# Self-attention steps: keys ahead of the scores, output product and residual ahead of the transposes

### Which function is being tuned?

```python
def self_attention(x, g, b, wq, wk, wv, wo, bo):      # x: (8, 256, 128)
    xn = layer_norm(x, g, b)
    q, k, v = xn @ wq, xn @ wk, xn @ wv               # 16 heads of 64
    sim = einsum('bhid,bhjd->bhij', q, k) * 64 ** -0.5
    out = einsum('bhij,bhjd->bhid', softmax(sim), v)
    return x + out.reshape(8, 256, 1024) @ wo + bo
```

### Which lines change?

In each step, on TensorE and in the same way on VectorE, the keys and their eviction move ahead of the scores and their maxima, and the output product and its residual move ahead of the transposes and their eviction. ScalarE's and GpSimd's queues are as before.

```diff
 # TensorE
             def slot(b, st):
                 T = b * STEPS + st
-                if T + 2 < steps:
-                    scores(T + 2)
                 use = key_of(s, b, st)
                 if use is not None:
                     pe.wait_ge(s["key_free"], use[0] * STEPS + use[1])
...
                     key(*use, 7)
+                if T + 2 < steps:
+                    scores(T + 2)
                 use = output_of(s, b, st)
...
                     value(*use, 6)
-                transposes(T)
-                if T == steps - 2:
-                    tail(1)
                 use = wo_of(s, b, st)
                 if use is not None:
                     pe.wait_ge(s["key_free"], min(b * STEPS + st + 7, steps))
                     project(*use)
+                transposes(T)
+                if T == steps - 2:
+                    tail(1)
 # VectorE
             def slot(b, st):
                 T = b * STEPS + st
-                if T + 2 < steps:
-                    maxima(T + 2)
                 use = key_of(s, b, st)
                 if use is not None:
                     key(*use, 7)
+                if T + 2 < steps:
+                    maxima(T + 2)
                 if T + 1 < steps:
                     inverse(T + 1)
...
-                turn(T)
                 use = wo_of(s, b, st)
                 if use is not None:
                     residual(*use)
+                turn(T)
```

### Where does the old version spend its time?

How to read it: one execution, slowest core, us unless ns; L and a number is a source line. 1 busy time by engine, 2 the same in 40 slices (tenths; PEclk the granted TensorE clock), 3 DMA queues, 4 the chain that set the end, 5 groups by cost and what they waited for, 6 DMA issues and landing times.

```text
span 2373.0 us, 36116 instructions
## 1 busy us (share of the span) xinstructions
PE 2168.3 (91%) x13420; PEld 1159.6 (49%) x13420; DVE 1942.8 (82%) x2255; ACT 1354.9 (57%) x2968; POOL 1434.7 (60%) x714
## 2 busy tenths in 40 slices
PE   8999999999988888888888898888887899999999
PEld 5666665575533333333333333333332466666557
DVE  6666657647699999999999999999999666665674
ACT  4555553434566766767677676767665455555333
POOL 3333322213488989989898988989897243334130
PEclk9999999999999999999999999999998899999999
DMA  3000001000200000000000000000000000000000
GB/s 131 1 1 1 1 18 40 1 1 0 93 13 1 1 4 5 14 1 1 3 5 14 1 1 1 7 3 1 1 1 14 1 1 1 1 1 1 0 1 18
DMA packets 9402, 24.17 MB, mean 10 GB/s; under 512 B 1360, under 2 KB 5808, under 8 KB 8208
## 3 DMA queue, kind: packets, MB, share of 16 engines
q1 hardware_dynamic: 9232, 21.87, 2.5%
HBM read 20.82 MB, written 1.05 MB: 9 GB/s over the span
## 4 chain that ended last, share of the span: by engine, by line
PE 49%; DVE 30%; issue 18%; ACT 2%; POOL 1%; DMA 0%; DVEq 0%; POOLq 0%
DVE ps L1311 14%; DVE arena L1316 8%; PE ps L385 6%; PE ps L368 5%; PE ps L396 5%; PE ps L409 5%; PE ps L688 4%; PE ps L1068 3%; PE ps L1000 3%; PE ps L416 2%; PE ps L373 2%; PE ps L663 2%; DVE arena L757 2%; PE ps L650 2%; DVE arena L759 2%
## 5 line engine op out<-in xcount | busy, mean ns | idle before, releaser
L1424 POOL TENSOR_TENSOR arena<-arena 128x1280 f32<-128x1280 f32 x256 | 757.9, 2965 | 119.5 <-DVE arena L1316 119.5
L1316 DVE TENSOR_TENSOR_SCAN arena<-arena,ps 128x640 f32<-128x640 f32 x512 | 761.3, 1487 | 17.7
L1068 PE MATMUL ps<-arena,rep 32*128 32x320 f32 x2048 | 420.1, 486 | 149.6 <-DVE arena L1316 140.1
L1239 ACT ACTIVATE arena<-ps 128x638 f32<-128x638 f32 x512 | 358.5, 700 | 296.7 <-PE ps L1060 283.5
L603 POOL TENSOR_TENSOR arena<-arena 128x1024 f32<-128x1024 f32 x128 | 242.3, 1893 | 413.4 <-DVE arena L522 413.4
L1060 PE MATMUL ps<-arena,rate 32*128 32x320 f32 x2048 | 420.1, 487 | 0.0
L1311 DVE TENSOR_TENSOR ps<-ps,arena 128x640 f32<-128x640 f32 x512 | 415.1, 811 | 3.7 <-PE ps L1068 3.5
L483 ACT ACTIVATE arena<-ps,arena 128x256 f32<-128x256 f32 x512 | 235.5, 473 | 258.3 <-DVE arena L516 258.3
L291 DVE COPY arena<-ps 128x512 f32<-128x512 f32 x436 | 288.4, 684 | 111.7 <-PE ps L409 75.0
L1068 PEld LDWEIGHTS ps<-arena,rep 32*128 32x128 f32 x2048 | 156.3, 185 | 416.6 <-DVE arena L1316 339.4
L288 ACT ACTIVATE arena<-ps 128x512 f32<-128x512 f32 (+2 forms) x380 | 200.6, 530 | 220.5 <-PE ps L668 74.6
(11 more groups left out here) (167 smaller groups left out, 3364.0 us busy)
## 6 DMA issues: line engine op xcount, KB each, us to landing
bq<-in_bq SPq DMA_DIRECT2D x5, 1024.0 KB, 7.3
bo<-in_bo SPq DMA_DIRECT2D x3, 1024.0 KB, 13.6
m<-in_mtaps SPq DMA_DIRECT2D x4, 512.0 KB, 6.4
resid<-in_x SPq DMA_DIRECT2D x4, 256.0 KB, 4.2
wk<-in_wk SPq DMA_DIRECT2D x2, 512.0 KB, 4.3
wv<-in_wv SPq DMA_DIRECT2D x2, 512.0 KB, 7.2
wo<-in_wo SPq DMA_DIRECT2D x2, 512.0 KB, 8.3
wf<-in_wf SPq DMA_DIRECT2D x2, 512.0 KB, 9.2
```

Source lines behind the costliest of these rows:

```text
L1068: mm = nc.tensor.matmul(ps_u(n, k), rep[rows, q * 8:q * 8 + 8, :].rearrange("p e n -> p (e n)"), B["u"][rows, p, i, :], start=True, stop=True)
L1239: nc.scalar.activation(B["da"][:, n % DEEP, :, 1:SEQ], ps_dt_pair[:, :, 1:SEQ], ACT.Exp).then_inc(s["da"], 1)
L1316: nc.vector.tensor_tensor_scan(whole(B["h"], n % HDEEP), whole(B["da"], n % DEEP), ps_dbu(n), 0.0, ALU.mult, ALU.add).then_inc(s["h"], 1)
L1424: nc.gpsimd.tensor_tensor(both, both, B["csb"][:, p:p + 1, :].to_broadcast([P, 4, SEQ]), ALU.mult).then_inc(s["hc"], 2)
```

### How long did it take before?

| | |
|---|---|
| time, median of 3 | 2375.22 us (2374.37 to 2375.26) |
| profiled execution | 2374.76 us, span 2373.0 us |
| granted TensorE clock, mean | 0.988 |
| TensorE (matmul) busy | 2168.3 us, 91% |
| VectorE busy | 1942.8 us, 82% |
| ScalarE busy | 1354.9 us, 57% |
| GpSimd busy | 1434.7 us, 60% |

### Did it help?

The kernel needs nearly the same time, 0.42% less.

| | before | after |
|---|---|---|
| time, median of 6 | 2374.23 us (2373.02 to 2375.26) | 2364.76 us (2360.29 to 2365.53) |
| ratio after / before | | 0.9958, 95% interval 0.9947 to 0.9968 |
| profiled execution | 2374.76 us, span 2373.0 us | 2360.29 us, span 2358.6 us |
| four steps, product to product, in the trace | 19.49 us | 19.16 us |

What follows compares the result with a forecast made beforehand. The prediction took TensorE to bound the two self-attention phases. From 2375.2 us it subtracted 5.0 for fewer shape changes and added 0.5 for tighter waits, giving 2370.7 us, range 2367 to 2374.5.

Steps and rivals of the forecast that it cites:

- only losses between groups and new waits could move the end: Both self-attention phases: TensorE is busy for all 240.00 us, so only its losses between matmul groups or a new wait count.
- one change of shape goes away per even step: Even self-attention steps: four operand shape changes become three with keys first, in 28 of each phase's 32 even steps.
- odd steps and the product's place gain nothing: Odd self-attention steps have two shape changes before and after; the output product's move changes none.
- the later scores would leave almost no slack: Steps 0 and 4, before the head outputs: 1.12 us of slack shrink to some 0.05; 0.02 us each, 0.5 us allowed.
- the price of one change of shape: TensorE between matmul groups: about 0.09 us per change, from transposes taking 0.96 us before scores, 0.87 before the output product.
- The sum of 2 x 28 x 0.09 = 5.0 us: Whole gain over both self-attention phases: 28 even steps in each, one shape change of 0.09 us saved per step.

### Why was the prediction wrong?

**The main cause.** In self-attention TensorE is the bound (busy for all of 240 us in the middle of the first phase, before and after), and it loses about 0.19 us at a change of operand shape between the scores (64 rows) and the transposes or keys beside them (full 128x128). With keys ahead of the scores, transposes and keys, both of full 128x128 shape, stand side by side, and each even step has three changes instead of four. That shortens four steps, two of them even, from 19.49 to 19.16 us in the trace. Over the 28 even steps of each phase that gain it makes 56 x 0.19 = 10.6 us, less about 0.8 us of a new wait, 9.8 us; the medians differ by 9.5 us, and the ratio of 0.9958 stands for 10 us.

**What held.** The forecast said that only losses between groups and new waits could move the end; that one change of shape goes away per even step, in 28 of 32 even steps per phase; that odd steps and the product's place gain nothing. With keys first in odd steps alone, and the product ahead of the transposes, the kernel took 2370.2 us against 2371.2 before (ratio 0.9997, 0.9988 to 1.0007). It also said that the later scores would leave almost no slack between ScalarE's copy of the transposes and the head outputs in steps 0 and 4, and allowed 0.02 us each; the trace has 0.03, about 0.8 us in all instead of 0.5.

**The step that failed** is the price of one change of shape: "a change of operand shape costs about 0.09 us". It was read from how much longer the transposes last, from start to start, when scores follow them than when the output product does. That is only the half which falls into the group before the change. The other half falls into the group behind it, whose first weights aren't loaded ahead and whose first matmul so comes later: the keys lasted 1.06 us behind scores and 0.96 us behind transposes, with a change of shape behind them both times. The sum of 2 x 28 x 0.09 = 5.0 us is therefore half of the gain. With the scores of each step split in two around the keys, 8 more changes in four steps made them 20.69 us long instead of 19.16, which is 1.53 us or 0.191 us for each change, and the kernel took 2407.23 us. The Trainium skill, page "TensorEngine Tiling (Array Packing)", section "Key Properties", states that a change of the tiling mode drains TensorE; the trace agrees that there is a cost, and puts it at these 0.19 us.

The forecast could have had both halves from the trace of the kernel before, where values stand between keys and transposes, all of the same full shape (the transposes begin at 171.69):

```profile
169.86 1.13 PE L368 MATMUL ps<-arena,m 128*128 128x256 f32 x4
170.83 1.02 PE L373 MATMUL ps<-wv,arena 128*128 128x512 f32 x2
```

Values (L373), with equal neighbours on both sides, took 171.69 - 170.83 = 0.86 us for as many columns as the keys. Keys (L368) took 0.97 us with scores ahead of them and values behind, and 1.06 us with scores ahead and head outputs behind. So 0.11 us fall at the start of a group, 0.09 at its end, and 0.20 make one whole change.

**What the forecast did not speak of** is why the product is moved along. Its move showed no gain of its own (2370.2 against 2371.2 us above), but with it back behind the transposes, next to keys that need the same bank of PSUM, the kernel took 2383.23 us: TensorE waited until VectorE had added the product to the residual, and each product cost 0.86 us more. The order on VectorE matters for the same reason: with keys first in even steps only, the keys of steps 1 and 5 were evicted behind the maxima, the product waited for their bank, and only about 2.5 us of the gain were left (2368.74 against 2371.2 us; the ratio of 0.9991, 0.998 to 1.0001, is not clear of no gain at all). With keys first in all steps but 3 and 7, that wait was gone and so was the tight place at the head outputs: 2362.18 against 2372.58 us, ratio 0.9953. VectorE's new order was not tried by itself.

### What carries over to other kernels?

Where TensorE is the bound and never waits, put groups of matmuls with the same operand shape next to each other, and count each change of shape that goes away with both of its halves: the longer end of the group before it and the missing early load of the group behind it. Read the price from a group with equal neighbours on both sides. Then look for what shares a PSUM bank among the new neighbours, since a wait for an eviction there (0.86 us per product) costs more than several changes of shape.

### What did the runs show of the hardware?

A change between the two packed shapes (groups that use only 64 rows or 64 columns of the array), 64-row scores to 64-column head outputs, is not dearer than one between a packed and a full shape: scores take 1.06 to 1.07 us from start to start with either behind them, when no wait is added, and head outputs 1.88 us behind scores (after) as behind keys (before). Not every change has the price of 0.19 us, though: transposes that scores follow took 1.02 us behind head outputs and 0.96 behind values of their own shape, so the start of the group costs 0.06 us there, where keys behind scores pay 0.10. What a change at the head outputs costs in full, no run shows. Between groups of the same full shape, the load of the next weights starts about 0.1 us ahead of its matmul (160.83 and 160.93), while the transposes before it are still shown as running until 160.06 + 1.04 = 161.10 (ends of matmuls are modelled). The Trainium skill, page "TensorE: Matmul & The Clock Gate", section "The mechanism", says that a weight load overlaps a running matmul only when their row groups differ; it also names a background weight buffer as a case, and here loads and matmuls that both use all 128 rows overlap.
